# Softmax maxima of an attention kernel: two heads side by side in the row halves of TensorE

**Profile.** The page is one execution under the profiler, slowest core; times in us unless marked ns, Lnnn a source line. Parts: engine busy times, 40 slices in busy tenths (PEclk is TensorE's granted clock), DMA queues, the critical chain, the costliest instruction groups (busy, mean ns, idle before and its releaser), DMA issues.

```text
span 234.8 us, 8459 instructions; the slowest of 8 cores (233.2 to 234.8 us)
## 1 busy us (share of the span) xinstructions
PE 226.1 (96%) x3046; PEld 167.9 (71%) x3046; DVE 174.6 (74%) x317; ACT 146.8 (63%) x223; POOL 173.9 (74%) x139
## 2 busy tenths in 40 slices
PE   6988999999999999999999999999999999999995
PEld 6922456666666755666676566788899989889994
DVE  3779659778888788888888889974568758857433
ACT  2376575685676656766856757477635477576771
POOL 6479789997576878497684968896992875866672
PEclk9999999999999999999999999999999999999999
DMA  4976634535507333560710340000000000000000
GB/s 110 259 211 157 159 92 115 181 75 130 181 3 186 83 119 85 119 178 6 179 25 4 95 111 3 0 3 3 3 3 3 4 3 3 0 3 28 3 3 22
DMA packets 11063, 17.32 MB, mean 74 GB/s; under 512 B 2040, under 2 KB 6160, under 8 KB 11024
## 3 DMA queue, kind: packets, MB, share of 16 engines
q1 hardware_dynamic: 10896, 16.77, 27.2%
q10 hardware_dynamic: 128, 0.02, 0.0%
HBM read 7.06 MB, written 0.26 MB: 31 GB/s over the span
## 4 chain that ended last, share of the span: by engine, by line
PE 87%; SPq 2%; issue 2%; ACT 2%; DVE 2%; DMA 2%; ACTq 0%; DVEq 0%; POOL 0%; POOLq 0%
PE psum L549 12%; PE psum L545 11%; PE psum L511 10%; PE psum L588 6%; PE psum L586 6%; PE psum L590 6%; PE psum L487 4%; PE psum L756 3%; PE psum L732 3%; PE psum L757 3%; PE psum L758 3%; PE psum L736 3%; PE psum L733 3%; PE psum L473 2%; PE psum L479 2%
## 5 line engine op out<-in xcount | busy, mean ns | idle before, releaser
L1039 POOL TENSOR_TENSOR probs_lo<-probs 128x1024 f16<-128x1024 f32 x48 | 97.0, 2032 | 31.1 <-ACT probs L886 30.0
L1125 DVE TENSOR_REDUCE mcol<-psum 128x1 f32<-128x1024 f32 x64 | 77.4, 1220 | 11.8 <-PE psum L511 11.5
L886 ACT ACTIVATE probs<-psum 128x1024 f32<-128x1024 f32 x64 | 65.5, 1025 | 31.1 <-PE psum L545 27.3
L586 PE MATMUL psum<-v_ext,probs 128*128 128x65 f16 x512 | 53.7, 192 | 0.0
L588 PE MATMUL psum<-v_ext,probs 128*128 128x64 f16 x512 | 53.7, 195 | 0.0
L590 PE MATMUL psum<-v_ext,probs_lo 128*128 128x65 f16 x512 | 53.5, 191 | 0.0
L586 PEld LDWEIGHTS psum<-v_ext,probs 128*128 128x128 bf16 x512 | 47.8, 97 | 5.7
L588 PEld LDWEIGHTS psum<-v_ext,probs 128*128 128x128 bf16 x512 | 47.6, 97 | 5.5
L590 PEld LDWEIGHTS psum<-v_ext,probs_lo 128*128 128x128 f16 x512 | 47.6, 99 | 0.0
L549 PE MATMUL psum<-q_both,k_stack 128*128 128x512 f16 (+1 forms) x160 | 38.1, 336 | 0.7 <-DMA k_one<-k_nat 0.7
L1057 POOL TENSOR_TENSOR h_lo<-h 128x256 f16<-128x256 f32 x48 | 30.7, 652 | 10.5 <-ACT h L924 9.7
(11 more groups left out here) (124 smaller groups left out, 427.5 us busy)
## 6 DMA issues: line engine op xcount, KB each, us to landing
stage<-late SPq DMA_DIRECT2D x9, 512.0 KB, 5.5
k_stack<-k_nat SPq DMA_DIRECT2D x32, 128.0 KB, 2.4
q_both<-q_nat SPq DMA_DIRECT2D x16, 128.0 KB, 2.5
k_one<-k_nat SPq DMA_DIRECT2D x16, 128.0 KB, 2.4
stage<-w_rest SPq DMA_DIRECT2D x3, 384.0 KB, 7.3
q_both<-q_nat SPq DMA_DIRECT2D x16, 64.0 KB, 2.0
xb<-x SPq DMA_DIRECT2D x2, 256.0 KB, 3.3
stage<-w_first SPq DMA_DIRECT2D x3, 128.0 KB, 4.8
```

Of the source, the lines that this page charges most:

```text
L586: pe.matmul(o, ph, v[:, 0:HEAD + 1], start=(kt == 0 and t == 0), stop=False, skip_group_check=True)
L886: nc.scalar.activation(probs[:, g % RING, :], unit_banks(("scores", g)).rearrange("p a b -> p (a b)"), ACT.Exp, scale=SCALE).then_inc(s_ex ...
L1039: nc.gpsimd.tensor_tensor(probs_lo[:, g % RING, :], p, high_half(p), ALU.subtract).then_inc(s_lop, 1)
L1125: nc.vector.reduce_max(mcol[:, pair % 2, h, t:t + 1], unit_banks(("max", m)), AX.XY).then_inc(s_red, 1)
```

**Starting point.**

- time, median of 3 runs: 235.92 us (235.55 to 236.41)
- profiled execution, its own time: 236.34 us
- its span, slowest core (all: 233.2 to 234.8): 234.8 us
- granted TensorE clock, mean: 1.0 on seven cores, 0.998 on one
- TensorE products, busy: 226.1 us (96%)
- VectorE, busy: 174.6 us (74%), of it 64 maxima at 1220 ns
- GpSimd, busy: 173.9 us (74%), of it 48 low parts at 2032 ns
- ScalarE, busy: 146.8 us (63%)
- TensorE in the chain that ended last: 87% of the span

**Computes.**

```python
q = einsum('bsd,dhk->bshk', x, Wq) + bq      # k and v alike; B, S, D = 4, 1024, 128; H, K = 16, 64
scores = einsum('bqhk,bshk->bhqs', q, k) * scale
attn = softmax(scores, axis=-1)
ctx = einsum('bhqs,bshk->bqhk', attn, v)
y = x + einsum('bqhk,hkd->bqd', ctx, Wo) + bo
...
h = relu(einsum('bsd,edh->ebsh', input_emb, W1) + b1[:, None, None, :])
expert_out = einsum('ebsh,ehd->ebsd', h, W2) + b2[:, None, None, :]
return einsum('bse,ebsd->bsd', routed, expert_out)
```

**Modification.** For pairs 3 to 7 a maxima tile is 128 queries of both heads against 512 keys: two products from the two row halves of `q_nat` and `k_nat`, one into each of the two banks. VectorE reduces each bank by itself, into `mhalf`; behind the last tile of a pair it takes the larger of the two key halves in one small reduction. The rows of both heads are then transposed, copied and placed together, once a pair instead of twice. The tiles of pairs 1 and 2 that read the stacks read `q_nat` and `k_nat` as well. The tiles run up to 12 steps ahead instead of 9, and six low parts of the probabilities instead of nine lie with VectorE in the middle of the kernel.

```diff
@@ -42,6 +42,7 @@
 
 
 STEPS = 8
+JOINT = 3
 TOTAL = PAIRS * STEPS
 LAG = 3
 RING = 4
...
@@ -90,10 +91,11 @@
         return [("proj", 2, "k0"), ("proj", 0, "v1"), ("rows", 0, 1), ("proj", 2, "k1"), ("proj", 2, "q"),
                 ("proj", 1, "v0"), ("rows", 1, 0), ("proj", 1, "v1")][s]
     if p < SPLIT:
-        return [("proj", p + 2, "k0"), ("rows", p, 1), ("proj", p + 2, "k1"), ("proj", p + 2, "q"),
-                ("ctx", p - 1, 0), ("rows", p + 1, 0), ("proj", p + 1, "v0"), ("proj", p + 1, "v1")][s]
-    return {0: ("rows", SPLIT, 1), 2: ("rows", SPLIT + 1, 0), 3: ("proj", SPLIT + 1, "v0"),
-            4: ("proj", SPLIT + 1, "v1"), 5: ("rows", SPLIT + 1, 1), 6: ("ctx", SPLIT - 1, 0),
+        return [("proj", p + 2, "k0"), ("rows", p, 1) if p < JOINT else None, ("proj", p + 2, "k1"), ("proj", p + 2, "q"),
+                ("ctx", p - 1, 0), ("rows", p + 1, 0) if p + 1 < JOINT else ("proj", p + 1, "v0"),
+                ("proj", p + 1, "v0") if p + 1 < JOINT else ("rows", p + 1, 0), ("proj", p + 1, "v1")][s]
+    return {2: ("rows", SPLIT + 1, 0), 3: ("proj", SPLIT + 1, "v0"),
+            4: ("proj", SPLIT + 1, "v1"), 6: ("ctx", SPLIT - 1, 0),
             8: ("ctx", SPLIT, 0), 11: CTX_BEHIND, 16: ("ctx", SPLIT, 1)}.get(g - SPLIT * STEPS)
 
 
...
@@ -115,8 +117,8 @@
 
 
 FIRST_MAX, NATURAL_MAX = 8, 6
-NATURAL = set(range(NATURAL_MAX)) | set(range(8, 12))
-MAX_DONE = [8, 8, 9, 10, 12, 14, 15, 16]
+MAX_DONE = [8, 8, 9, 10, 12, 14, 15, 16, 17, 18, 20, 21, 22, 23, 25, 26, 27, 28]
+MAX_LEAD, MAX_LAST = 12, {44: 57, 45: 59, 46: 61, 47: 62, 48: 64}
 MAX_FASTER = 44
 
 
...
@@ -125,7 +127,7 @@
     def done(i):
         if i < 0:
             return FIRST_MAX
-        return MAX_DONE[i] if i < STEPS else min(i + 9 + max(0, min(i - MAX_FASTER, 4)), 8 * PAIRS)
+        return MAX_DONE[i] if i < len(MAX_DONE) else MAX_LAST.get(i, min(i + MAX_LEAD, 8 * PAIRS) if i < 44 else 8 * PAIRS)
     return range(done(g - 1), done(g))
 
 
...
@@ -159,7 +161,7 @@
 
 def low_by_vector(g):
 
-    return (STEPS <= g < MAX_FASTER and g % 4 == 3) or g in (53, 55, 56, 58, 60, 61, 63)
+    return (STEPS <= g < MAX_FASTER and g % 6 == 4) or g in (53, 55, 56, 58, 60, 61, 63)
 
 
 def lows_done(g, by_vector):
...
@@ -233,11 +235,12 @@
 
         q_nat, k_nat = sb("q_nat", [P, 2, 2, QUERIES], F16), sb("k_nat", [P, 2, 2, KEYS], F16)
         q_both = sb("q_both", [P, STACKS, 2, 2, QUERIES], F16)
-        q_stack, q_max = q_both[:, :, :, 0, :], q_both[:, :, :, 1, :]
+        q_stack, q_max = q_both[:, :, 0, :, :], q_both[:, :, 1, :, :]
         k_stack = sb("k_stack", [P, STACKS, 2, KEYS], F16)
         k_one = sb("k_one", [P, STACKS, 2, KEYS], F16)
         v_ext = sb("v_ext", [P, 2, KT, 2, V1 + 1], F16)
         mcol, mrow = sb("mcol", [P, 2, 2, QT], F32), sb("mrow", [QT, 2, 2, P], F16)
+        mhalf, mrow_joint = sb("mhalf", [P, 2, 2, QT, 2], F32), sb("mrow_joint", [2 * QT, 2, P], F16)
         probs, probs_lo = sb("probs", [P, RING, 2 * 512], F32), sb("probs_lo", [P, RING, 2 * 512], F16)
         rden = sb("rden", [P, 2, QT], F32)
         ctx = sb("ctx", [P, 2, QT, P], F32)
...
@@ -410,7 +414,7 @@
                 sp.wait_ge(s_phi, PROJ_AT[pair, "q"] + 1)
                 for h in range(2):
                     high = q_nat[h * HEAD:(h + 1) * HEAD, pair % 2, 0, :].unsqueeze(1).to_broadcast([HEAD, 2, QUERIES])
-                    sp.dma_start(q_both[0:HEAD, b, h, :, :], high).then_inc(s_kq[b], 16)
+                    sp.dma_start(q_both[0:HEAD, b, :, h, :], high).then_inc(s_kq[b], 16)
 
             def place_q_low(pair):
                 b = pair % STACKS
...
@@ -498,10 +502,20 @@
             def max_tile(m):
                 pair, h, t = m // 8, m // 4 % 2, m % 4
                 b = pair % STACKS
-                if m in NATURAL:
+                if pair >= JOINT:
+                    t, c = m % 8 // 2, m % 2
+                    pe.wait_ge(s_phi, PROJ_AT[pair, "q"] + 1)
+                    pe.wait_ge(*unit_free(("max", m)))
+                    for i in range(2):
+                        r = slice(i * HEAD, (i + 1) * HEAD)
+                        ins = pe.matmul(unit_banks(("max", m))[:, i, :], q_nat[r, pair % 2, 0, t * P:(t + 1) * P],
+                                        k_nat[r, pair % 2, 0, c * 512:(c + 1) * 512], start=True, stop=True)
+                    ins.then_inc(s_mx, 1)
+                    return
+                if not NATURAL_MAX <= m < FIRST_MAX:
                     pe.wait_ge(s_phi, PROJ_AT[pair, "k1" if pair == 0 else "q"] + 1)
                     r = slice(h * HEAD, (h + 1) * HEAD)
-                    q, k = q_nat[r, pair, 0, :], k_nat[r, pair, 0, :]
+                    q, k = q_nat[r, pair % 2, 0, :], k_nat[r, pair % 2, 0, :]
                 else:
                     pe.wait_ge(*stacks_placed(pair))
                     q, k = q_stack[:, b, h, :], k_stack[:, b, h, :]
...
@@ -513,6 +527,12 @@
                 ins.then_inc(s_mx, 1)
 
             def rows_of_max(pair, h):
+                if pair >= JOINT:
+                    pe.wait_ge(s_mc, pair - JOINT + 1)
+                    pe.wait_ge(*bank7_free(("rows", pair, h)))
+                    pe.transpose(psum[0:2 * QT, 7, 0:P], mcol[:, pair % 2, :, :].rearrange("p h t -> p (h t)"),
+                                 ident[:]).then_inc(s_mt, 1)
+                    return
                 pe.wait_ge(s_red, 8 * pair + 4 * h + 4)
                 pe.wait_ge(*bank7_free(("rows", pair, h)))
                 pe.transpose(psum[0:QT, 7, 0:P], mcol[:, pair % 2, h, :], ident[:]).then_inc(s_mt, 1)
...
@@ -530,12 +550,13 @@
                 if g == 0:
                     pe.wait_ge(s_ones, STACKS)
                 if g == FIRST_USE[pair]:
+                    pe.wait_ge(*stacks_placed(pair))
                     pe.wait_ge(*second_stacks_placed(pair))
                 if UNIT_BEFORE["scores", g]:
                     pe.wait_ge(*unit_free(("scores", g)))
                 q = slice(q0, q0 + nq)
                 for second in range(2):
-                    if second and g == FIRST_USE[pair, h]:
+                    if second and g == FIRST_USE[pair, h] and (pair < JOINT or h == 0):
                         pe.wait_ge(s_row[h], 16 * (pair + 1))
                     for i, kt in enumerate(keys):
                         k = slice(kt * P, (kt + 1) * P)
...
@@ -829,8 +850,8 @@
                     act.wait_ge(*stacks_placed(pair - 2))
                 if (pair, piece) == (2, "k0"):
                     act.wait_ge(s_mx, NATURAL_MAX)
-                if (pair, piece) == (3, "k0"):
-                    act.wait_ge(s_mx, 12)
+                elif pair >= 3 and piece == "k0":
+                    act.wait_ge(s_mx, 8 * (pair - 1))
                 if piece == "q":
                     nc.scalar.activation(q_nat[:, pair % 2, 0, :], src, ACT.Identity, bias=bias).then_inc(s_phi, 1)
                 else:
...
@@ -843,6 +864,13 @@
                 act.wait_ge(s_mt, i + 1)
                 if pair >= 2:
                     act.wait_ge(s_row[h], 16 * (pair - 1))
+                if pair >= JOINT:
+                    nc.scalar.activation(mrow_joint[:, pair % 2, :], psum[0:2 * QT, 7, 0:P], ACT.Copy,
+                                         bias=HEADROOM / SCALE, scale=-1.0).then_inc(s_mr, 1)
+                    act.wait_ge(s_mr, i + 1)
+                    act.dma_start(q_max[HEAD:HEAD + 1, pair % STACKS, :, :].rearrange("p h q -> p (h q)"),
+                                  mrow_joint[:, pair % 2, :]).then_inc(s_row[0], 16)
+                    return
                 nc.scalar.activation(mrow[:, pair % 2, h, :], psum[0:QT, 7, 0:P], ACT.Copy,
                                      bias=HEADROOM / SCALE, scale=-1.0).then_inc(s_mr, 1)
                 act.wait_ge(s_mr, i + 1)
...
@@ -1120,6 +1148,14 @@
             def reduce_tile(m):
                 pair, h, t = m // 8, m // 4 % 2, m % 4
                 dve.wait_ge(s_mx, m + 1)
+                if pair >= JOINT:
+                    t, c = m % 8 // 2, m % 2
+                    nc.vector.reduce_max(mhalf[:, pair % 2, :, t, c], unit_banks(("max", m)), AX.X).then_inc(s_red, 1)
+                    if m % 8 == 7:
+                        dve.wait_ge(s_red, m + 1)
+                        dve.wait_ge(s_mt, ROWS_AT[pair - 2, 1 if pair - 2 < JOINT else 0] + 1)
+                        nc.vector.reduce_max(mcol[:, pair % 2, :, :], mhalf[:, pair % 2, :, :, :], AX.X).then_inc(s_mc, 1)
+                    return
                 if t == 0 and pair >= 2:
                     dve.wait_ge(s_mt, ROWS_AT[pair - 2, h] + 1)
                 nc.vector.reduce_max(mcol[:, pair % 2, h, t:t + 1], unit_banks(("max", m)), AX.XY).then_inc(s_red, 1)
```

More of the change, by code:

```diff
@@ L160, in low_by_vector @@
 def low_by_vector(g):
-    return (STEPS <= g < MAX_FASTER and g % 4 == 3) or g in (53, 55, 56, 58, 60, 61, 63)
+    return (STEPS <= g < MAX_FASTER and g % 6 == 4) or g in (53, 55, 56, 58, 60, 61, 63)
 def lows_done(g, by_vector):
```

(3 more changed lines are left out.)

**Effect.** Change in run time: +4.4%.

| | before | after |
|---|---|---|
| time, median of 5 runs each | 236.25 us (235.55 to 236.72) | 246.28 us (246.04 to 246.89) |
| ratio, 95% interval | | 1.0435 [1.0418, 1.0452] |
| span of the profiled execution | 234.8 us | 244.7 us |

The kernel became 10 us, 4.35%, slower.

The account below looks back on a forecast made before the run. The prediction took TensorE to bound the stretch where the change acts; -8.6 us (halves), -0.8 us (transposes) and +9.0 us (gaps) gave -0.4 us, so about 235.5 us, range 231.0 to 239.0 us.

Parts of the forecast that it names:

- The sum of TensorE's work: TensorE's savings and added gaps over the whole change: -8.6 - 0.8 + 9.0 = -0.4 us, so about 235.5 us.
- the halves at the same time: Maxima tiles of pairs 3 to 7: both row halves run together, 0.215 instead of 0.43 us each; 40 tiles save 8.6 us.
- gaps around 64-row work: TensorE starts 0.10 us late before and behind 64-row tiles of pairs 1 to 7; about 45 groups cost 9.0 us.
- saved in transposes: On TensorE five row transposes fall away, 0.18 us each until the next product starts; about 0.8 us saved.
- the strongest rival named: In the joint maxima tiles the halves don't run together, only gaps stay: 244.1 us; chance of slower in all 0.35.
- the idle share of an engine covers the change in the low parts of the probabilities: VectorE gives GpSimd three low parts, 3 x 2.03 us, which GpSimd's idle share covers.
- little waiting was to be expected: The row of maxima arrives two steps ahead of its use instead of three; little waiting expected, no size given.

**Why the prediction was wrong.**

The main cause: after the change TensorE waits for VectorE, mostly before bank 7, the one bank of PSUM through which projections and transposes pass in turn. The kernel had been bound by TensorE alone between 36 and 180 us (one wait of 0.3 us); after it, 8.7 us of waits stand there, every one for VectorE. With the 40 reductions of the joint tiles cut to half their columns (1220 to 692 ns each; such a kernel leaves out the maxima over half the keys) and the rest of the change kept, the time fell from 246.28 to 237.30 us; the same cut gave nothing in the kernel before (235.60 against 235.93 us). So some 9 of the 10 us are VectorE's lateness and its consequences.

**The sum of TensorE's work: close.** The prediction, about 235.5 us, had 8.6 us saved by the halves at the same time, 9.0 us lost in gaps around 64-row work and 0.8 us saved in transposes, in all -0.4 us. The halves do overlap: two 512-column products end 0.39 us after the first one's start instead of 0.60. A joint tile with its gaps takes 0.44 us; read from the stacks in the same place it took 0.46 us, and up to step 44, where that kernel met a wait for its stacks, the two ran within 0.4 us of each other. The lone 64-row tiles of pairs 1 and 2 take 0.66 us where a 128-row tile ahead of a like transpose took 0.49 us (86.00 to 86.49 us in the kernel before); put back on the stacks they gave about 1 to 2 us. The five transposes were not timed by themselves (five at the 0.18 us that the prediction read are 0.9 us, not 0.8). As a check of the whole sum: the kernel with the halved reductions is 1.4 us over the kernel before with 2.3 us of waits left, so TensorE's own work has grown little, if at all. So the strongest rival named, that the halves would not overlap (244.1 us), came near the time by another mechanism and was wrong.

**The step that failed: that the idle share of an engine covers the change in the low parts of the probabilities, and that little waiting was to be expected.** The prediction let GpSimd's idle share cover the three low parts that VectorE gives up, and put the waiting at nothing, with no sum behind it; 8.7 us of waits stood in its place. GpSimd did cover its three, since TensorE waits for it nowhere between 36 and 180 us. But the step weighed averages. VectorE was busy 11.2 of 14 us before and 10.95 after; its share says nothing of when it reads bank 7. VectorE works in a fixed order, and each low part of a projection or a context that it has to read before bank 7 comes free stands behind whatever comes earlier in that order: a low part of probabilities, or a reduction. The diff moved the six low parts of probabilities to other steps, and the prediction counted how many they were, not where they stood. Moved alone, in the kernel before, they cost 7.9 us (243.41 against 235.50 us). Put back alone, in the kernel after, they gave about 4 us (242.14 against 246.28 us).

Part of it is that these steps are just those in which GpSimd makes the low parts of the late weights, the output and expert weights that are loaded during the kernel. Timeline of VectorE, then of GpSimd, then of TensorE in the kernel after, around 72 us:

```profile
69.50 3.16 DVE L1188 TENSOR_TENSOR probs_lo<-probs 128x1024 f16<-128x1024 f32 x1
72.59 1.21 DVE L1153 TENSOR_REDUCE mhalf<-psum 128x2 f32<-128x1024 f32 x1
73.72 0.73 DVE L1146 SCALAR_TENSOR_TENSOR k_nat<-psum,cols_sb,k_nat 128x512 f16<-128x512 f32 x1
```

```profile
69.45 2.13 POOL L1074 TENSOR_TENSOR late_lo<-stage,late_hi 128x1024 f16<-128x1024 f32 x1 [2.16 <-ACT late_hi L922]
```

```profile
72.79 0.39 PE L511 MATMUL psum<-k_nat,q_nat 64*128 64x512 f16 x2
73.95 0.39 PE L511 MATMUL psum<-k_nat,q_nat 64*128 64x512 f16 x2 [0.77 <-DVE mhalf L1153]
74.61 0.38 PE L477 MATMUL psum<-xT_hi,w_hi 128*128 128x512 f16 x1 [0.27 <-DVE k_nat L1146]
```

VectorE's low part starts 0.05 us after GpSimd's and ends 1.08 us after GpSimd's end at 71.58: it takes 3.16 us where it takes 1.21 us alone. Reduction and low part of k behind it are late, and so is TensorE, twice in one step. The Trainium skill (SBUF — State Buffer, SBUF: two separate sides) says that an operation of VectorE with two SBUF inputs and one of GpSimd that reads SBUF hold a pair of ports exclusively, so that the second waits for the first; the trace agrees, with that end 1.08 us behind GpSimd's. In the kernel with the halved reductions it is the other way round at this place: VectorE starts 0.48 us earlier than GpSimd and takes 1.22 us, and GpSimd's low part takes 2.73 instead of 2.13 us. With the six low parts three steps later they take 1.22 us each and 2 to 3 us come back, but the waits don't all go: even an ordinary low part makes one of 1.25 us.

**A stall cost more than its own length.** Around 139 us, after the last of these meetings (again 3.16 us), a projection is held up by 1.62 to 1.64 us, on the cores with a lower clock and on the others alike. On some cores the clock then falls. Windows of the kernel after around that wait, cores 0 and 5 (granted clock third from the right):

```profile
core 0: us, PE busy (x) PEld busy (x) DVE busy (x) ACT busy (x) POOL busy (x), PEclk, DMA share, GB/s
138.00:140.50 2.50, 0.87 (x7) 0.37 (x6) 2.40 (x6) 0.47 (x1) 2.50 (x2) 1.00 0.71 166
140.50:143.00 2.50, 2.50 (x35) 1.60 (x34) 1.84 (x2) 1.71 (x2) 1.18 (x2) 1.00 0.65 151
...
core 5: us, PE busy (x) PEld busy (x) DVE busy (x) ACT busy (x) POOL busy (x), PEclk, DMA share, GB/s
138.00:140.50 2.50, 0.90 (x21) 0.55 (x17) 2.48 (x4) 1.02 (x1) 2.50 (x2) 1.00 0.55 132
140.50:143.00 2.50, 2.46 (x7) 0.98 (x8) 1.83 (x3) 0.69 (x1) 1.70 (x1) 0.57 0.80 186
```

Both had TensorE at work for 0.9 of 2.5 us; then core 0 goes on at 2.4 GHz, and core 5 runs at a granted clock of 0.57, most of it at the lower level, 1.2 GHz. The three cores with a fall like this end at 244.5 to 244.7 us, the others at 242.0 to 242.6; from the end of the wait to the end of the span the three take 104.1 to 104.2 us and the others 102.4 to 102.6, so a fall costs about 1.7 us. Why these three cores and not the others is open. Each of the five timed runs had one to four cores with a mean clock of 0.993, and the time is that of the slowest core. The slowest of the other cores was 0.2 to 2.1 us quicker, 1.1 us on average: about so much of the 10 us goes with the falls. With the low parts back at their old places no core showed it (clock 1.0 on all).

**What the order of the change costs by itself.** With the low parts at their old places, and so without those meetings, the kernel still took 242.14 us, 6.1 us over the kernel before. Of that 1 to 2 us are the lone tiles. The rest, 4 to 5 us, goes with waits for VectorE that the old order doesn't have: the transpose of the joint rows stands in bank 7 behind the projection of v (1.8 us of waits for v's low part) and one step behind the last maximum (1.0 us). Which of the longer lead, the exchanged uses of bank 7 and the shorter distance makes which part was not separated. That these waits rest on VectorE's time was not tested in this kernel by itself; in the change as a whole the halved reductions, with the order kept, removed both of these waits of the transpose of the rows.

**What to carry to other kernels.**

An engine with a fifth of its time free can still set the pace of the one that is full: look at what it must read before a shared buffer comes free, and at what stands ahead of that in its order. When a change moves work between engines or steps, run that move alone first; here a one-line choice that the diff carried along cost 7.9 us by itself, in the kernel before. For a suspected engine, shorten its operations with the order kept, in the kernel before as well as after: 9.0 against 0.3 us showed here which engine it was, though not by which of its operations.

**What the runs showed of the hardware.**

- Two 64-row products of 512 columns from the two row halves end 0.39 us after the first one's start, two from the same half 0.60 us. The tile starts 0.12 us after the last 128-row context product, where a 128-row tile starts 0.03 us after it, and what follows starts 0.32 us after the joint tile's start. So one joint tile between 128-row work gains 0.02 us (0.44 against 0.46 us). A lone 64-row tile ahead of a transpose loses 0.17 us (0.66 against 0.49 us).
- VectorE's low part of 128x1024 took 1.21 us alone and 3.16 us when a like operation of GpSimd had started 0.05 us before it. Where VectorE's had started 0.48 us earlier, it took 1.22 us, and GpSimd's 2.73 instead of 2.13 us.
- After the same wait of TensorE, 1.62 to 1.64 us, the granted clock fell on three cores (0.50 to 0.57 over 2.5 us) and not on the other five (1.00); where it fell, the rest of the span was about 1.7 us longer.
